# First attention by query halves, masks and norm weights in the turned keys, centring in the weights, new orders

## The diff under test

- The first attention goes by halves of its queries (j), each with its own maxima, split, turning, second scores and exponents. The second scores and the products with the values are matmuls of 128 columns that go round the four groups of rows, with a new assignment of banks.
- The masked query copies go; the masked key copies serve both scorings. In the second attention the masks and the product of the norm weights are applied as the turned keys are copied, so the keys take four ScalarE copies for each batch row. Keys and queries are scaled by their norms on VectorE ahead of the turning, and the maxima are taken from unscaled queries and scaled afterwards.
- The centring ahead of the query projection and of the last layer goes into the weights: a product with a matrix of 1/256 and a subtraction, once each. The unnormed rows are turned.
- The softmax sums and the values of the second attention are computed by halves, each sum with its own reciprocal.
- x and context are loaded apart, the identity is made on GpSimd, and loads and instruction orders are new.

```diff
-        score_banks = ((sc, (gen[0], gen[1], up[0], up[1])), (sc, sc))
-        again_banks = (((gen[0], gen[1], up[0], up[1]),) * 2, (sc, (up[0], up[1], sc[0], sc[1])))
-        turned_banks = (up[1], up[0])
+        score_banks = ((sc, (up[0], up[1], gen[0], gen[1])), (sc, (up[0], up[1], gen[0], up[0])))
+        again_banks = ((sc, (up[0], up[1], gen[0], gen[1])), (sc, (sc[0], up[1], gen[0], up[0])))
-        key_banks = (sc[2], sc[3])
...
-            sp.dma_start(xc[0][:, :, :], io["xc"][0]).then_inc(loaded[0], 16)
-            sp.dma_start(consts[:, :], io["consts"]).then_inc(c_in, 16)
-            sp.dma_start(xc[1][:, :, :], io["xc"][1]).then_inc(loaded[1], 16)
-            sp.wait_ge(loaded[1], 16)
-            sp.dma_start(kvw[:, :, :], io["kvw"]).then_inc(kv_in, 16)
+            for b in range(B):
+                sp.dma_start(xc[b][:, 0, :], io["xc"][b, :, 0, :]).then_inc(loaded[b], 16)
+                sp.dma_start(xc[b][:, 1, :], io["xc"][b, :, 1, :]).then_inc(ctx_loaded[b], 16)
+            sp.wait_ge(ctx_loaded[1], 16)
             sp.dma_start(small[:, :, :], io["small"]).then_inc(small_in, 16)
             sp.dma_start(ebias[:, :], io["e_b"].to_broadcast([128, E])).then_inc(small_in, 16)
+            sp.wait_ge(w1_cast, 16)
+            sp.dma_start(qof[:, :, :, :], io["qof"]).then_inc(qof_in, 16)
+            sp.dma_start(kvw[:, :, :], io["kvw"]).then_inc(kv_in, 16)
             load_rows(K_B, Q_B, kv_rows_in)
             sp.dma_start(sw2[:, :], io["sw2"]).then_inc(small_in, 16)
-            sp.wait_ge(w1_cast, 16)
+            sp.wait_ge(w2_cast, 16)
             load_rows(Q_B, ROWS, rows_in)
...
+            def key_weights():
+                pool.wait_ge(c_in, 16)
+                P.tensor_tensor(wqk[:, :], consts[:, W_Q:W_Q + C], consts[:, W_K:W_K + C], ALU.mult).then_inc(wqk_made, 1)
+                pool.wait_ge(wqk_made, 1)
+                P.tensor_tensor(wqk_pair[:, :, :], wqk[:, :].unsqueeze(2).to_broadcast([128, C, PAIR]),
+                                consts[:, ODD:ODD + PAIR].unsqueeze(1).to_broadcast([128, C, PAIR]), ALU.mult)\
+                    .then_inc(wqk_made, 1)
...
+                P.tensor_tensor(f_scaled[:, :, :], qof[:, 2, :, :], rows[:, F_S:F_S + 1, :].to_broadcast([128, C, D]),
+                                ALU.mult).then_inc(f_scaled_made, 1)
...
+            def pair_second_keys(b, c, p):
                 act.wait_ge(kT_out, nth(kT_out, b, 1))
+                act.wait_ge(wqk_made, 2)
+                nc.scalar.activation(kT_pair[b][:, c, p, :], kv_banks[b][:, c * S:(c + 1) * S], ACT.Identity,
+                                     scale=wqk_pair[:, c, p:p + 1]).then_inc(kT_paired, 1)
...
+            def exp_first(b, j, g):
+                act.wait_ge(again0, nth_exp(b, j, g))
+                nc.scalar.activation(probs0[b][:, PAIR * g:PAIR * g + PAIR, :, j * 128:(j + 1) * 128],
+                                     again_banks[b][j][g][:, :].rearrange("n (p i m) -> n p i m", p=PAIR, i=C), ACT.Exp)\
                     .then_inc(exp0, 1)
...
-            def ln_center(s, b):
-                dve.wait_ge(ln_var[s], nth(ln_var[s], b, 1))
-                V.tensor_scalar(xn[s][b][:, :], ln_src[s][b], mv[s][b][:, 0:1], None, ALU.subtract)\
-                    .then_inc(ln_done[s], 1)
...
+            def scale_keys(b):
+                dve.wait_ge(k_rrms, nth(k_rrms, b, 1))
+                V.tensor_scalar(k_scaled[b][:, :], k_tok[b][:, :], rrms_k[b][:, :], None, ALU.mult).then_inc(k_scaled_done, 1)
+            def scale_queries(b):
+                dve.wait_ge(q_rrms, nth(q_rrms, b, 1))
+                V.tensor_scalar(q_scaled[b][:, :], q_tok[b][:, :], rrms_q[b][:, :], None, ALU.mult).then_inc(q_scaled_done, 1)
+            def center_queries():
+                dve.wait_ge(qof_in, 16)
+                dve.wait_ge(qw_mean, 1)
+                V.tensor_tensor(qw[:, :, :], qof[:, 0, :, :], sc[0][:, 0:D].unsqueeze(1).to_broadcast([128, C, D]),
+                                ALU.subtract).then_inc(qw_made, 1)
+            def center_last():
+                dve.wait_ge(fw_mean, 1)
+                V.tensor_tensor(fw[:, :, :], f_scaled[:, :, :], sc[1][:, 0:D].unsqueeze(1).to_broadcast([128, C, D]),
+                                ALU.subtract).then_inc(fw_made, 1)
...
+                V.tensor_scalar(parts[:, :, 0:8:2], own, rrms_q[b][:, :], None, ALU.mult).then_inc(nm1, 1)
                 dve.wait_ge(nm1, nth(nm1, b, 2 * half + 1))
-                V.tensor_tensor(parts[:, :, 1:8:2], own, parts[:, :, 0:8:2], ALU.subtract).then_inc(nm1, 1)
-            def divide_second(b):
-                dve.wait_ge(pv1, nth(pv1, b, 1))
-                V.reciprocal(rec1[b][:, :], gen[b][:, D:2 * D]).then_inc(rec1_done, 1)
-                dve.wait_ge(rec1_done, nth(rec1_done, b, 1))
-                V.tensor_tensor(flat(att1T[b]), gen[b][:, 0:D], rec1[b][:, :], ALU.mult).then_inc(att1T_kept, 1)
+                V.scalar_tensor_tensor(parts[:, :, 1:8:2], own, rrms_q[b][:, :], parts[:, :, 0:8:2], ALU.mult,
+                                       ALU.subtract).then_inc(nm1, 1)
+            def invert_second(b, c):
+                dve.wait_ge(den1, nth(den1, b, c + 1))
+                V.reciprocal(rec1[b][:, c * S:(c + 1) * S], up[c][:, 0:S]).then_inc(rec1_done, 1)
+            def divide_second(b, c):
+                dve.wait_ge(pv1, nth(pv1, b, c + 1 if b else 2))
+                dve.wait_ge(rec1_done, nth(rec1_done, b, c + 1))
+                V.tensor_tensor(att1T[b][:, c, :], value_banks[b][c][:, c * S:(c + 1) * S], rec1[b][:, c * S:(c + 1) * S],
+                                ALU.mult).then_inc(att1T_kept, 1)
...
             ln_moments('P', loaded[1], 16, 1)
-            ln_apply('P', 1)
             max_first(0, 0, 0)
             max_first(0, 0, 1)
             max_first(0, 0, 2)
             max_first(0, 0, 3)
+            max0_split(0, 0)
+            ln_apply('P', 1)
             max_first(0, 1, 0)
             max_first(0, 1, 1)
             max_first(0, 1, 2)
             max_first(0, 1, 3)
-            max0_split(0)
+            max0_split(0, 1)
             max_first(1, 0, 0)
             max_first(1, 0, 1)
             max_first(1, 0, 2)
             max_first(1, 0, 3)
+            max0_split(1, 0)
             max_first(1, 1, 0)
             max_first(1, 1, 1)
             max_first(1, 1, 2)
             max_first(1, 1, 3)
-            max0_split(1)
-            raw_first(0)
+            max0_split(1, 1)
             divide_first(0)
...
+            def mean_queries():
+                pe.wait_ge(qof_in, 16)
+                pe.wait_ge(mean_set, 1)
+                pe.wait_ge(exp0, nth_exp(1, 1, 0))
+                    last = mm(sc[0][:, 0:D], mean[:, :], qof[:, 0, c, :], start=c == 0, stop=c == C - 1)
+                last.then_inc(qw_mean, 1)
+            def mean_last():
+                pe.wait_ge(f_scaled_made, 1)
+                pe.wait_ge(mean_set, 1)
+                pe.wait_ge(kT_paired, nth(kT_paired, 1))
+                for c in range(C):
+                    last = mm(sc[1][:, 0:D], mean[:, :], f_scaled[:, c, :], start=c == 0, stop=c == C - 1)
+                last.then_inc(fw_mean, 1)
...
+            def again_scores(b, j, *groups):
+                for g in groups:
+                    wait_free(again_free[b][j][g])
                 for p in range(PAIR):
+                    for i in range(C):
+                        n = C * p + i
+                        for g in groups:
+                            mm(again_banks[b][j][g][:, n * 128:(n + 1) * 128],
+                               pair_rows(k_pair[b], g)[:, p, i * 128:(i + 1) * 128],
+                               pair_rows(xn["P"][b], g)[:, j * 128:(j + 1) * 128], start=n == 0, stop=False,
+                               skip_group_check=True)
+            def again_max(b, j):
+                pe.wait_ge(nm0_rows, nth(nm0_rows, b, j + 1))
+                for g in exp_order[b][j]:
+                    for p in range(PAIR):
+                        last = mm(again_banks[b][j][g][:, p * D:(p + 1) * D],
+                                  pair_rows(pick, g)[:, p:p + 1].to_broadcast([ROWS_OF, 128]),
+                                  pair_rows(nmax0_rows[b], g)[:, j * 128:(j + 1) * 128].unsqueeze(1)
+                                  .to_broadcast([ROWS_OF, C, 128]),
+                                  start=False, stop=p == 1, skip_group_check=True)
+                    last.then_inc(again0, 1)
...
+                for f in range(2):
+                    for i in range(C):
+                        for t in range(4):
+                            last = mm(gen[1][32 * t:32 * t + 32, j * D + f * 128:j * D + (f + 1) * 128],
+                                      val0[b][:, i, 4 * f + t, :],
+                                      probs0[b][:, 4 * f + t, i, j * 128:(j + 1) * 128], start=i == 0, stop=i == C - 1,
+                                      skip_group_check=True)
```

(155 more changed lines are left out.)

516 lines of the change are left out of this document (230 added, 286 removed).

## The program it belongs to

```python
x = x + xattn0(layernorm(x), ctx, ctx)       # 8 heads of 16 of the 128 rows; attention over the 256 columns
x = x + moe(layernorm(x))                    # 8 experts, top 2 by sigmoid gate, plus a shared expert
x = x + xattn1(layernorm(x), ctx)            # 16 heads of 16; q and k are RMS-normed with weights
x = x + ffn(layernorm(x))                    # one 256 x 256 linear, output rows scaled, plus bias

def layernorm(x): return (x - mean(x)) / sqrt(var(x) + 1e-5)
def xattn0(q, k, v):                         # q, k, v: (heads, 16, 256)
    s = einsum('bdm,bdn->bmn', q, k) / 4
    return einsum('bmn,bcn->bcm', softmax(s), v)
def xattn1(x, ctx):                          # the text part of the context is empty here
    q = rms(x @ q_w.T + q_b) * norm_q_w
    k = rms(ctx @ k_img_w.T + k_img_b) * norm_k_img_w
    v = ctx @ v_img_w.T + v_img_b
    return softmax(q k / 4) v @ o_w.T + o_b
```

## Where the time went without the edit

| what | value |
|---|---|
| time, median of 2 | 79.67 us (79.66 to 79.68) |
| the profiled execution: its own time, its span | 80.39 us, 78.6 us |
| TensorE busy | 65.2 us (83%) |
| VectorE busy | 52.6 us (67%) |
| ScalarE busy | 34.0 us (43%) |
| GpSimd busy | 17.5 us (22%) |
| granted TensorE clock of that core, mean | 0.978 |
| chain of waits: TensorE, VectorE, ScalarE | 39%, 12%, 9% |
| chain of waits: time with no wait shown | 31% |

### One profiled run, no edit

How to read it: one execution, slowest core, us unless ns; L and a number is a source line. 1 busy time by engine, 2 the same in 40 slices (tenths; PEclk the granted TensorE clock), 3 DMA queues, 4 the chain that set the end, 5 groups by cost and what they waited for, 6 DMA issues and landing times.

```text
span 78.6 us, 1567 instructions; the slowest of 8 cores (77.0 to 78.6 us)
## 1 busy us (share of the span) xinstructions
PE 65.2 (83%) x579; PEld 38.4 (49%) x579; DVE 52.6 (67%) x148; ACT 34.0 (43%) x89; POOL 17.5 (22%) x44
## 2 busy tenths in 40 slices
PE   3998499979999999999789974967898999938450
PEld 2342223335345466568455872764477755717130
DVE  5533999968233551869997999779853993693440
ACT  0095800356918485655538718221496039010100
POOL 1034650000000063302100674270300000400550
PEclk9999975899999999999999999999999999999999
DMA  1922922899999994000000000000000000000003
GB/s 28 235 55 27 296 84 89 173 185 172 154 167 116 241 328 185 4 0 13 0 0 0 0 0 0 0 8 0 0 0 0 8 0 0 0 0 0 4 6 128
DMA packets 2167, 5.32 MB, mean 68 GB/s; under 512 B 368, under 2 KB 880, under 8 KB 2160
## 3 DMA queue, kind: packets, MB, share of 16 engines
q1 hardware_dynamic: 1728, 3.65, 17.1%
q0 software_dynamic: 432, 1.57, 12.3%
HBM read 6.54 MB, written 0.26 MB: 87 GB/s over the span
## 4 chain that ended last, share of the span: by engine, by line
PE 39%; issue 31%; DVE 12%; ACT 9%; POOL 5%; POOLq 0%; ACTq 0%
PE gen L842 6%; ACT probs L468 4%; DVE h_tok L680 3%; PE sc L1066 3%; PE gen L1095 3%; PE gen L953 3%; PE gen L837 2%; PE up L1005 2%; PE gen L1100 2%; DVE rec L727 2%; PE gen L1025 2%; PE gen L1019 2%; PE sc L1055 1%; POOL rstdP L296 1%; PE up L1066 1%
## 5 line engine op out<-in xcount | busy, mean ns | idle before, releaser
L601 DVE TENSOR_REDUCE nmax<-sc 128x2 f32<-128x512 f32 x12 | 7.6, 682 | 1.1 <-PE sc L892 1.1
L849 PE MATMUL sc<-idle 128*128 128x512 bf16 (+1 forms) x17 | 5.8, 476 | 2.5 <-DVE nmax L601 1.3
L892 PE MATMUL sc<-k_pair,xnP 32*128 32x512 f32 x24 | 6.9, 753 | 0.1
L712 DVE TENSOR_REDUCE nmax<-sc 128x4 f32<-128x512 f32 x6 | 3.8, 684 | 2.1 <-PE sc L1055 1.7
L292 POOL TENSOR_SCALAR veM<-mvM 128x1 f32<-128x1 f32 x2 | 0.4, 190 | 20.7 <-DVE mvM L550 20.7
L849 PEld LDWEIGHTS sc<-idle 128*128 128x128 bf16 x17 | 2.0, 121 | 5.6 <-DVE nmax L601 2.3
L434 ACT ACTIVATE probs<-sc 128x512 f32<-128x512 f32 x6 | 3.3, 605 | 3.2 <-PE sc L939 3.2
L953 PE MATMUL gen<-probs,val 128*32 128x256 f32 x64 | 4.3, 385 | 0.1
L928 PE MATMUL up<-q_pair,xc 32*128 32x512 f32 x12 | 4.2, 637 | 0.0
L292 POOL TENSOR_SCALAR veF<-mvF 128x1 f32<-128x1 f32 x2 | 0.7, 348 | 15.6 <-DVE mvF L550 15.6
L842 PE MATMUL sc<-kvw,ctxT 128*128 128x256 f32 x16 | 4.0, 386 | 0.0
(11 more groups left out here) (187 smaller groups left out, 168.3 us busy)
## 6 DMA issues: line engine op xcount, KB each, us to landing
w<-in_w POOLq DMA_DIRECT2D x3, 512.0 KB, 13.2
rows<-in_rows SPq DMA_DIRECT2D x1, 768.0 KB, 6.9
qof<-in_qof SPq DMA_DIRECT2D x1, 768.0 KB, 8.4
xc<-in_xc SPq DMA_DIRECT2D x2, 256.0 KB, 3.6
kvw<-in_kvw SPq DMA_DIRECT2D x1, 512.0 KB, 4.5
small<-in_small SPq DMA_DIRECT2D x1, 264.0 KB, 4.9
rows<-in_rows SPq DMA_DIRECT2D x1, 256.0 KB, 8.0
out_y<-probs SPq DMA_DIRECT2D x2, 128.0 KB, 1.8
```

The costliest lines, as they stand in the source:

```text
L601: V.tensor_reduce(nmax0[b][:, j, PAIR * g:PAIR * g + PAIR], score_banks[b][j][g][:, :].rearrange("m (p n) -> m p n", p=PAIR), AX.X, ALU.ma ...
L712: V.tensor_reduce(nmax1[b][:, 4 * r:4 * r + 4], second_banks[b][r][:, :].rearrange("p (h n) -> p h n", h=4), AX.X, ALU.max, negate=True).t ...
L849: mm(out[:, 0:columns], idle[:, 0:128], idle[:, 0:columns], start=True, stop=True)
L892: mm(score_banks[b][j][g][:, :], pair_rows(xn["P"][b], g)[:, j * 128:(j + 1) * 128], pair_rows(k_pair[b], g)[:, :, :].rearrange("r p n -> ...
```

## Timing with the edit

New time over old: 0.959, so faster.

| what | before | after |
|---|---|---|
| time, median | 79.67 us (79.48 to 80.48, 10 runs) | 76.61 us (76.1 to 78.55, 11 runs) |
| ratio to the kernel before, 95% interval | | 0.959 (0.954 to 0.963) |
| the profiled execution: its own time, its span | 80.39 us, 78.6 us | 76.43 us, 74.7 us |
| spans of the eight cores in it | 77.0 to 78.6 us | 72.9 to 74.7 us |
| TensorE busy in the span | 65.2 us (83%) | 67.4 us (90%) |

The change makes the kernel 3.06 us faster. Forecast were 74.0 us in a range of 70.8 to 77.8; the direction and the range held, the size was forecast as 5.7 us and measured as 3.1.

The account below looks back on a forecast made before the run. It took the first attention as bound by order and TensorE, not VectorE. Gains of 4.2 - 1 + 1.1 + 1.0 = 5.3 us from 79.7 gave 74.4, taken as 74.0 us, range 70.8 to 77.8.

Parts of the forecast that it names:

- an earlier end of the first row's attention: First attention: exponents start after four maxima instead of eight, so normed rows come at 24.9 us, a gain of 4.2 us.
- the largest term: First attention: the 4.2 us gain from the first row's normed rows coming at 24.9 us.
- The terms that held: Ahead of the second attention 1.1 us, and at the end, rows turned without waiting for statistics and centring, 1.0 us.
- The step from the sum of 74.4 us to 74.0: Whole kernel: the summed terms gave 74.4 us, and 74.0 us was taken as the forecast.
- an earlier start of the second row: Second batch row: its earlier start gains about 1 us, set against about the same for new waits.
- new waits: Whole kernel: new waits cost about the same as the roughly 1 us gained by the second row's earlier start.
- a lighter TensorE load: First attention: lighter load lowers the granted clock, taking back 5 us or more, 81.5 us with added ScalarE copies; slower 0.05.
- late query weights: Ahead of the gate: query weights land late and TensorE stands still, taking back 5 us or more; slower 0.05.
- the key and value projections and the query weights: Expert stage: these projections and the wait for query weights now stand there and may give back 1 us.
- The entry of the second attention: Ahead of the second attention: masked copies leave the chain and a turning moves earlier, a gain of 1.1 us.
- Centring and statistics out of the last chain: At the end: rows are turned without waiting for statistics and centring, 72.71 to 73.75 us, a gain of 1.0 us.
- The halved reciprocals: Second attention: counted as nothing, since TensorE has the last product of the first row in between.

## Looking back

### Why the prediction had the direction right and the size too large

**The main cause.** The kernel went from 79.67 to 76.61 us because of what changed from the entry of the second attention on. In the profiles of both kernels, the stretch from the second row's addition of the experts to the last addition took 25.38 us before and 21.69 after, the same on all eight cores within 0.02 us: 3.69 us less. Up to that addition nothing was won; its median start over the cores at full TensorE clock is 49.46 us before and 49.78 after. Four runs price the parts of the 3.69 us. With only the end changed (centring of the last layer in its weights, softmax sums and values by halves), the old kernel took 77.93 us in the median of three executions, beside 79.78 unchanged, and the stretch was 1.9 us shorter. In the changed kernel, turning the first row's queries behind the last expert product again made the stretch 0.76 us longer (77.47 us), putting the centring of the last rows back 1.16 us (78.03 us), and one reciprocal of 256 columns in place of two halves 0.57 us (77.28 us). These three make 2.5 of the 3.69 us. No run ties the other 1.2 us to one edit; the masked query copies that left the entry and the new second scores are among what is left.

**The first attention: the step that failed.** The forecast took 4.2 us for an earlier end of the first row's attention, less 1 us given back later. It reasoned that VectorE's maxima ended at 20.23 us, that the rest of the first attention would by then be done, and that only the 4.65 us from inversion to normed rows remained. Measured at full clock, the first row's normed rows start at a median of 27.37 us before and 27.56 after: nothing is gained. The failed step is that the maxima would still end at 20.2 and that all else would be done by then. They ended at 23.4 on the slowest core, and VectorE then still waited 0.57 us for the turned value products (0.30 to 1.12 us on six of the eight cores). On a pair of cores at full clock the maxima ended at 19.18 before and 23.21 after. They moved because the scores that they wait for stand in one order on TensorE with the second scores and the value products, and TensorE was busy for 5.93 of 6.00 us from 14 to 20 us. VectorE waited 3.29 us for scores between 13 and 22 us, where it had waited 0.29 before and run ahead; the values of a half and its second scores now stand ahead of the next scores. The grouping of the second scores did not make room: TensorE was busy for 16.68 us before and 16.63 after of the 18 us from 8 to 26, and in the old order the second scores already ran beside first scores (on the core before, two of each started between 11.94 and 11.96 us). The forecast itself named TensorE as the limit of this stage and then let the end of VectorE's maxima set the time.

The 1.15 us that the slowest cores of the two profiles show at this point are mostly the clock: that core before ran at 0.74 of the full clock from 8 to 14 us, and a full-clock core of the same execution started its normed rows at 27.37, not 28.43. With the old first attention and the old place of the key projections put back in the changed kernel, and TensorE's idle time at 8 us filled, the normed rows started at a median of 27.26 us. The cores at full clock took 74.3 us, for 73.9 in the changed kernel. The 0.4 us are a low estimate for the two together, since in that run the cores that kept their clock were those that were early already.

**Luck in the range.** The time fell into the forecast range although the largest term was worth nothing. The terms that held (1.1 and 1.0 us) alone would have given 77.6 us. The rest came from the reciprocal, which the forecast had at nothing, and from gains in the second attention that it did not name. The step from the sum of 74.4 us to 74.0 rested on no row, and neither did the 1 us each for an earlier start of the second row and for new waits.

**The clock.** The forecast feared that a lighter TensorE load would lower the granted clock. The load did not get lighter, and all eight cores of the changed kernel's profile had a mean clock of 0.998 to 1.000. Nor did TensorE stand still for late query weights: ahead of the product of the means it waited 0.22 or 0.23 us on the cores read, and that for exponents of ScalarE. Three mixtures were run, the changed kernel with the old first attention put back, and none kept the clock throughout. In one, TensorE idled for 1.94 us at 8 us on the slowest core, which then ran at 0.79 and 0.64 in the two windows from 8 to 20 us, and the kernel took 79.36 us. With that gap filled, full clock lasted to 40 us, then four of eight cores fell, after 1.20 us without work ahead of the second row's normed rows, and it took 78.49 us. With the key projections moved out of the wait for the first normed rows, TensorE idled for 1.70 us and the kernel took 81.68 us. In the changed kernel these two waits are filled, the first with value products of the second row and idle matmuls (27.22 us), the second with its longer key and value products (36.07 us). A lower clock is dear: the eight-product group took 1.04 us on a core that kept its clock and 1.91 us on one that lost it. The Trainium skill, "TensorE: Matmul & The Clock Gate", section "What's actually happening", has the clock follow how busy TensorE has been recently. These runs agree only in part: where the clock fell, a wait had come before, but after the same wait of 1.20 us four cores fell and four did not. Why is open; the four that fell had come at least 0.26 us later to the end of that wait. It also stays open how fast an old first attention with every gap filled would be; it was not tried.

**What was given back in the expert stage.** The forecast allowed 1 us for the key and value projections and the query weights. From the first row's normed rows to the second row's addition of the experts the cores at full clock took 22.08 us before. After, five cores took 21.95 us and three 22.47 to 22.72. On the pair of full-clock cores TensorE was busy 19.62 us in this stretch before and 20.70 after. So the added work went into waits: nothing was given back on five cores, and 0.4 to 0.6 us on three.

**The entry of the second attention: right.** The forecast took 1.1 us from masked query copies that leave the path and a turning that moves earlier. The first score came 1.21 us after the second row's addition of the experts before and 0.11 us ahead of it after, 1.32 us. The turning put back took 0.80 of them; the masked copies were not tested alone.

**Centring and statistics out of the last chain: right.** The forecast took 1.0 us (from 72.71 to 73.75 us). Put back, the centring brought its statistics with it: 1.04 us of rows in the chain, 1.16 us on every core behind the experts, 1.4 us in time.

**The halved reciprocals: a missed term.** The forecast counted them as nothing, because TensorE has the first row's last product in between. Undone, they cost 0.57 us behind the experts on every core and 0.7 us in time, and the chain went over the 1.77 us of the single reciprocal. The product hides a part, not all.

**Terms against time.** The full-clock cores gain 3.6 us (77.5 to 73.9), the time 3.1. The time is that of the slowest core, and the cores of the changed kernel differ more: 72.9 to 74.7 us in its profile, with no lower clock to explain it. All of this spread is there before the second attention: the second row's addition of the experts starts at 48.50 to 50.29 us, and every core takes the same time from there. About 1 us of it stands between cores 0 and 7 at the first row's normed rows. Another part is time in which TensorE waited for nothing that the profile shows: core 7 waited 0.62 us so ahead of the first gate product, cores 3 and 6 0.36 us, core 0 not at all. What stood behind it was not settled.

### What to carry to other kernels

Releasing exponents after half of the maxima did not end the first row's attention sooner here, where one engine takes the scores, the second scores and the value products in order: add up what stands ahead of the next score on that engine before you let the consumer's own end set the time. Work that left the chain at the end was won in full for the centring and its statistics (1.04 us of rows, 1.16 us measured) and in part for the reciprocal started on half of its sums (0.8 us shorter, 0.57 us won), and such a change can be tried alone on the old kernel first. On eight cores read the clock of each core before explaining a milestone: the slowest core of a profile may be the one with a lower clock, and then its rows show a gain or a loss that the program doesn't have. A stretch between two late milestones, taken on every core, can be the better measure: here it agreed within 0.05 us on all cores of every profile, where the spans of the cores differed by up to 1.8 us at the same clock.

### What the runs showed of the hardware

Four row groups at once took no longer than two. In the changed kernel 16 float32 score matmuls of 128 columns over four row groups take as long as 8 over two; the trace has two records for each, so it shows x32 and x16 (TensorE's timeline of core 7):

```profile
11.05 1.17 PE L961 MATMUL sc<-xnP,k_pair 32*128 32x128 f32 x32
...
53.46 1.16 PE L1113 MATMUL sc<-q_scaledT,kT_pair 32*128 32x128 f32 x16
```

The Trainium skill, "TensorE: Matmul & The Clock Gate", section "Part 3: Packing small matmuls — row/col tiling", says that matmuls on different row groups run at the same time; this trace agrees, with 1.17 us for 16 matmuls and 1.16 us for 8.

Unexpected was how little idle time went with a lower clock: 1.20 and 1.70 us without work in an otherwise full stage, on some cores and not on others with the same wait. One such fall cost 1.6 to 1.7 us: with the old first attention put back, the stretch from the second row's normed rows to its addition of the experts took 12.04 to 12.06 us on the cores that kept their clock and 13.63 to 13.74 on those that lost it. That is more than the 0.4 us between the two kernels at full clock.
